# First layer's experts by segment, the router in two parts, fewer unread products, outputs turned a unit later

## What was changed

The tiles are normalized, transposed and copied in segment order instead of row order. The logits of one segment follow the transposes of the next, so they stand between them; the unread products ahead are 8 instead of 14. A shared unit takes a segment, and its addition to x is one instruction of 512 columns instead of four of 128. The sigmoid of all 16 tiles comes ahead of the shared units. The router runs twice: over the first segment's four tiles (26 steps spread over 8 shared units), then over the other 12 tiles (26 steps spread over the 16 expert units). `comb` is indexed in segment order. Ahead of the recurrence, 7 and 1 unread products stand instead of 16 and 2. In `attention` the outputs are turned one unit later.

```diff
+def layer_norm(nc, link, dst, src, stats, small, done, tiles=range(NT)):
+    for q, i in enumerate(tiles):
+        ins = nc.vector.bn_stats(stats[:, q, :], src[:, i, :])
...
+    ORDER = [i for c in range(SEGS) for i in seg_tiles(c)]
+    seg = [xT[:].rearrange("p (b t) -> p b t", b=B)[:, :, SEG * c:SEG * c + SEG] for c in range(SEGS)]
+    xv = x[:].rearrange("p (b c q) d -> p c b q d", b=B, q=SEG // P)
...
-                nc.scalar.copy(xT[:, CH * c:CH * c + CH], ps[c][:]).then_inc(xT_done, 1)
-            act.wait_ge(logit, 1)
+                nc.scalar.copy(seg[c], ps[c][:].rearrange("p (b t) -> p b t", b=B)).then_inc(xT_done, 1)
+            act.wait_ge(logit, SEGS)
...
-            for _ in range(14):
+            for _ in range(8):
                 nc.tensor.matmul(ps[6][:], ident[:], xT[:, 0:CH], start=True, stop=True)
-            turn_tiles(nc, pe, ps, xn, ident, xn_done, xT_ps)
+            def turn(c):
+                for q, i in enumerate(seg_tiles(c)):
+                    pe.wait_ge(xn_done, 4 * c + q + 1)
+                    nc.tensor.transpose(ps[c][:, P * q:P * q + P], xn[:, i, :], ident[:]).then_inc(xT_ps, 1)
+            def logits(c):
+                pe.wait_ge(xT_done, c + 1)
+                for q, i in enumerate(seg_tiles(c)):
+                    j = E0 * (4 * c + q)
+                    mm = nc.tensor.matmul(ps[7][:, j:j + E0], xT[:, P * i:P * i + P], rw[:], start=True, stop=True)
+                mm.then_inc(logit, 1)
+            turn(0)
             pe.wait_ge(ld_c, 32)
-            pe.wait_ge(xT_done, NC)
-            for i in range(NT):
-                mm = nc.tensor.matmul(ps[7][:, E0 * i:E0 * i + E0], xT[:, P * i:P * i + P], rw[:], start=True, stop=True)
-            mm.then_inc(logit, 1)
+            for c in range(1, SEGS):
+                turn(c)
+                logits(c - 1)
+            logits(SEGS - 1)
...
-                up(n, n % 2, wsh[:, n // NC], xT[:, CH * c:CH * c + CH])
+                up(n, n % 2, wsh[:, n // NC], seg[c])
...
+            ve.wait_ge(esig, 1)
+            link(nc.vector.tensor_scalar(flat(sc[:]), flat(sc[:]), 1.0, None, ALU.add))
+            link(nc.vector.reciprocal(flat(sc[:]), flat(sc[:])))
-            COMPARE, COUNT = 12, 20
-            ROUTER, PER_UNIT = COUNT + 11, 4
-            def router_step(k):
+            COMPARE, COUNT = 10, 18
+            ROUTER = COUNT + 8
+            def router_step(k, lo, n):
+                at = slice(lo, lo + n)
+                scores, v, mask, total, beats = sc[:, at], s[:, at], rk[:, at], tot[:, at], rank[:, at]
...
                 elif COMPARE <= k < COUNT:
                     j = 2 * (k - COMPARE)
-                    ins = compare(nc, s[:], rank, E0, range(j, j + 2))
+                    ins = compare(nc, v, beats, E0, range(j, j + 2))
...
-                elif COUNT <= k < COUNT + 4:
-                    i = 4 * (k - COUNT)
-                    ins = count(nc, rk[:], rank, E0, range(i, i + 4))
+                elif k == COUNT:
+                    link(count(nc, mask, beats, E0))
...
+            def shared(n):
                 ve.wait_ge(y_ps, n + 1)
                 ve.wait_ge(acc_done, n + 2)
-                for q, i in enumerate(tiles):
+                at_x = xv[:, n % NC]
+                nc.vector.scalar_tensor_tensor(out=at_x, in0=ps[4 + n % 2][:].rearrange("p (b q d) -> p b q d", b=B, d=D), scalar=0.5,
+                                               in1=at_x, op0=ALU.mult, op1=ALU.add).then_inc(acc_done, 1)
...
                 hidden(n + 1)
                 shared(n)
-                for k in range(PER_UNIT * n, min(PER_UNIT * n + PER_UNIT, ROUTER)):
-                    router_step(k)
+                for k in range(ROUTER * n // SHARED, ROUTER * (n + 1) // SHARED):
+                    router_step(k, 0, 4)
             for e in range(E0):
...
                 expert(e)
+                for k in range(ROUTER * e // E0, ROUTER * (e + 1) // E0):
+                    router_step(k, 4, NT - 4)
...
-            for _ in range(16):
+            for _ in range(7):
                 idle_product()
             for i in range(4):
                 pe.wait_ge(nx_done, i + 1)
                 nc.tensor.transpose(ps[0][:, P * i:P * i + P], nx[:, i, :], ident[:]).then_inc(nxT_ps, 1)
-            for _ in range(2):
-                idle_product()
+            idle_product()
...
-                                                   scalar=comb[:, tile, u:u + 1], in1=x[:, tile, :],
+                                                   scalar=comb[:, 4 * (c + 1) + i, u:u + 1], in1=x[:, tile, :],
...
-    g = (t - LAG - PV_LAG - 1) // UNITS - 1
-    return g if (t - LAG - PV_LAG - 1) % UNITS == 0 and 0 <= g < HALVES else None
+    g = (t - LAG - PV_LAG - 2) // UNITS - 1
+    return g if (t - LAG - PV_LAG - 2) % UNITS == 0 and 0 <= g < HALVES else None
...
-    for t in range(T_END + 2):
+    for t in range(T_END + 3):
```

More of the change, by code:

```diff
@@ L93, in ln_moments @@
         link(moments_step(nc, k, stats, small))
-def layer_norm(nc, link, dst, src, stats, small, done, n=NT):
-    for i in range(n):
-        ins = nc.vector.bn_stats(stats[:, i, :], src[:, i, :])
+def layer_norm(nc, link, dst, src, stats, small, done, tiles=range(NT)):
+    for q, i in enumerate(tiles):
+        ins = nc.vector.bn_stats(stats[:, q, :], src[:, i, :])
     link(ins)
     ln_moments(nc, link, stats, small)
-    for i in range(n):
-        nc.vector.tensor_scalar(dst[:, i, :], src[:, i, :], small[:, 0, i:i + 1], small[:, 1, i:i + 1],
+    for q, i in enumerate(tiles):
+        nc.vector.tensor_scalar(dst[:, i, :], src[:, i, :], small[:, 0, q:q + 1], small[:, 1, q:q + 1],
                                 ALU.subtract, ALU.mult).then_inc(done, 1)
@@ L383, in _ @@
             add_products(1)
[L386 to L390, removed]
 def grouped_experts(nc, own, a, m, ps):
@@ L418, in grouped_experts @@
     SHARED = NSH * NC
-    first = xT[:].rearrange("p (b t) -> p b t", b=B)[:, :, 0:SEG]
+    ORDER = [i for c in range(SEGS) for i in seg_tiles(c)]
+    seg = [xT[:].rearrange("p (b t) -> p b t", b=B)[:, :, SEG * c:SEG * c + SEG] for c in range(SEGS)]
+    xv = x[:].rearrange("p (b c q) d -> p c b q d", b=B, q=SEG // P)
+    first = seg[0]
     with nc.Block() as block:
@@ L506, in _ @@
             nc.vector.memset(rk[:], 0.0).then_inc(acc_done, 2)
-            layer_norm(nc, link, xn, x, stats, small, xn_done)
+            layer_norm(nc, link, xn, x, stats, small, xn_done, ORDER)
             flat = lambda t: t.rearrange("p i e -> p (i e)")
[L510 to L513, removed]
@@ L514, in _ @@
-            COMPARE, COUNT = 12, 20
-            ROUTER, PER_UNIT = COUNT + 11, 4
-            assert ROUTER <= PER_UNIT * SHARED
-            def router_step(k):
+            COMPARE, COUNT = 10, 18
[6 more added lines that the diff above has]
+                scores, v, mask, total, beats = sc[:, at], s[:, at], rk[:, at], tot[:, at], rank[:, at]
+                g = [gs[:, j, at] for j in range(6)]
+                v_g = flat(v).rearrange("p (ig q) -> p ig q", q=E0 // NG)
+                keep = g[4].rearrange("p i (g o) -> p (i g) o", o=1).broadcast_to([P, n * NG, E0 // NG])
+                mem = [flat(v).rearrange("p (i g q) -> p i g q", i=n, g=NG)[:, :, :, q] for q in range(4)]
@@ L520, in router_step @@
                 if k == 0:
-                    ve.wait_ge(esig, 1)
-                    link(nc.vector.tensor_scalar(flat(sc[:]), flat(sc[:]), 1.0, None, ALU.add))
+                    link(nc.vector.tensor_tensor(v, scores, bias[:].rearrange("p (o e) -> p o e", o=1).broadcast_to([P, n, E0]),
+                                                 ALU.add))
                 elif k == 1:
-                    link(nc.vector.reciprocal(flat(sc[:]), flat(sc[:])))
+                    nc.vector.tensor_tensor(g[0], mem[0], mem[1], ALU.add)
@@ L525, in router_step @@
+                    nc.vector.tensor_tensor(g[1], mem[2], mem[3], ALU.add)
+                    nc.vector.tensor_tensor(g[2], mem[0], mem[1], ALU.max)
+                    link(nc.vector.tensor_tensor(g[3], mem[2], mem[3], ALU.max))
                 elif k == 2:
-                    link(nc.vector.tensor_tensor(s[:], sc[:], bias[:].rearrange("p (o e) -> p o e", o=1).broadcast_to([P, NT, E0]),
-                                                 ALU.add))
+                    nc.vector.tensor_tensor(g[0], g[0], g[1], ALU.max)
@@ L528, in router_step @@
+                    link(nc.vector.tensor_tensor(g[4], g[2], g[3], ALU.add))
                 elif k == 3:
[L529 to L532, removed]
+                    link(nc.vector.tensor_tensor(g[0], g[0], g[4], ALU.max))
@@ L533, in router_step @@
                 elif k == 4:
-                    nc.vector.tensor_tensor(gs[:, 0], gs[:, 0], gs[:, 1], ALU.max)
-                    link(nc.vector.tensor_tensor(gs[:, 4], gs[:, 2], gs[:, 3], ALU.add))
+                    link(compare(nc, g[0], beats, NG, range(NG)))
                 elif k == 5:
```

(54 more changed lines are left out.)

## The program it belongs to

```python
x = x + gated_recurrence(layernorm(x), ...)
# first layer's experts: E = 16, groups NG = 4, TKG = 2, K = 4, two shared experts
logits = xn @ router_w.T
scores = sigmoid(logits);  s = scores + bias
group_score = top_k(s.reshape(-1, NG, E // NG), 2)[0].sum(-1)
masked = where(expert in the TKG best groups, s, -1.0)
topk_idx = top_k(masked, K)[1]
tw = take(scores, topk_idx);  tw = 2.5 * tw / (tw.sum(-1) + 1e-20)
routed = sum over e of combine[:, e] * (silu(xn @ gate_e) * (xn @ up_e)) @ down_e
x = x + routed + silu(xn @ sh_gate) * (xn @ sh_up) @ sh_down
# second layer: step over 1024 tokens, y_t = h_t C^T, layer norm of y
h_t = gelu(h_{t-1} @ A.T + layernorm(x)_t @ B.T)
x = x + layernorm(y) * gamma + beta
x = x + 0.3 * experts2(attention(layernorm(x)))
```

## Where the time went without the edit

| | |
|---|---|
| median of 3 runs | 1390.07 us (1386.63 to 1391.84) |
| profiled execution, its own time | 1389.21 us |
| its span in the trace | 1387.4 us, mean granted clock 0.986 |
| busy: PE, DVE, ACT | 1318.5, 870.5, 772.9 us |

### One profiled run, no edit

The page is one execution under the profiler, slowest core; times in us unless marked ns, Lnnn a source line. Parts: engine busy times, 40 slices in busy tenths (PEclk is TensorE's granted clock), DMA queues, the critical chain, the costliest instruction groups (busy, mean ns, idle before and its releaser), DMA issues. The chain is left out here.

```text
span 1387.4 us, 32694 instructions
## 1 busy us (share of the span) xinstructions
PE 1318.5 (95%) x12246; PEld 847.2 (61%) x12246; DVE 870.5 (63%) x2801; ACT 772.9 (56%) x3893; POOL 78.0 (6%) x130
## 2 busy tenths in 40 slices
PE   5798799999999999999999999799999999999998
PEld 3565467888788887888866666423333333336776
DVE  5894974555555554555544442788999999933333
ACT  3101123555555555555555555368989898994333
POOL 0360000000000000000000000310000000000000
PEclk9899999999999999999999999899999999998999
DMA  2001021001000000000000000000000000000001
GB/s 54 0 1 35 13 60 40 20 25 53 19 19 24 20 25 13 25 25 24 3 2 2 2 2 2 16 1 1 2 1 2 1 1 2 1 2 8 15 20 34
DMA packets 19128, 21.35 MB, mean 15 GB/s; under 512 B 3800, under 2 KB 17696, under 8 KB 18976
## 3 DMA queue, kind: packets, MB, share of 16 engines
q1 hardware_dynamic: 18144, 18.56, 4.7%
q10 hardware_dynamic: 832, 0.79, 0.2%
HBM read 18.29 MB, written 1.05 MB: 14 GB/s over the span
## 5 line engine op out<-in xcount | busy, mean ns | idle before, releaser
L794 PE MATMUL banks<-c_fill,c_A 128*128 128x320 f16 (+1 forms) x1760 | 422.4, 282 | 0.0
L1003 DVE TENSOR_TENSOR c_h<-c_hall,c_h 128x2 f16<-128x2 f32 x1024 | 164.1, 160 | 328.1 <-ACT c_hall L769 328.1
L767 ACT ACTIVATE c_h<-banks 128x2 f16<-128x2 f32 x1024 | 176.4, 172 | 278.8 <-PE banks L842 274.4
L1504 DVE TENSOR_REDUCE d_mx<-banks 128x2 f32<-128x1024 f32 x256 | 295.9, 1215 | 9.7 <-PE banks L1390 7.5
L1250 ACT ACTIVATE d_ex<-banks 128x512 f32<-128x512 f32 x512 | 269.2, 604 | 20.9 <-PE banks L1417 17.3
L845 PE MATMUL banks<-c_h,c_A 128*128 128x2 f16 x1024 | 181.7, 177 | 0.0
L809 PE MATMUL banks<-xT,wt 128*128 128x128 f32 x768 | 179.1, 315 | 0.0
L837 PE MATMUL banks<-c_h,c_A 128*128 128x2 f16 x1024 | 178.5, 174 | 0.0
L769 ACT ACTIVATE c_hall<-banks 128x2 f32<-128x2 f32 x1024 | 177.2, 173 | 0.0
L1430 PE MATMUL banks<-d_ex,d_vs 128*32 128x256 f32 x2048 | 163.2, 391 | 10.2 <-ACT d_ot L1256 10.1
L771 ACT ACTIVATE c_hq<-banks 128x2 f16<-128x2 f32 x1023 | 171.2, 167 | 0.0
(11 more groups left out here) (251 smaller groups left out, 1715.9 us busy)
## 6 DMA issues: line engine op xcount, KB each, us to landing
wt<-in_moe SPq DMA_DIRECT2D x64, 192.0 KB, 2.4
e_wt<-in_moe SPq DMA_DIRECT2D x8, 256.0 KB, 2.7
x<-in_x SPq DMA_DIRECT2D x4, 256.0 KB, 4.3
out_dram<-x SPq DMA_DIRECT2D x4, 256.0 KB, 2.3
d_sel<-in_sel SPq DMA_DIRECT2D x1, 768.0 KB, 5.8
wo_rep<-in_WoT ACTq DMA_DIRECT2D x8, 64.0 KB, 5.0
b_wsh<-in_moe SPq DMA_DIRECT2D x2, 192.0 KB, 3.1
ident<-in_ident ACTq DMA_DIRECT2D x1, 64.0 KB, 2.5
```

Source lines behind the costliest of these rows:

```text
L767: nc.scalar.activation(h1[:, s, :], guess(s), ACT.Gelu, scale=1.0 / ZSCALE).then_inc(h1_done, 1)
L794: nc.tensor.matmul(ps[6 - 2 * (s // HALF)][:, P:P + n], A12[:, 0, :], fill[:, 0:n], start=False, stop=True, skip_group_check=True)
L1504: nc.vector.tensor_reduce(mx[:, g % 2, kh, tile, 2 * heads:2 * heads + 2], banks[:, pair(use):pair(use) + 2, :], AX, ALU.max).then_inc(pai ...
```

## Measured

The edit saved 1.3% of the run time.

The changed kernel takes 1370.93 us (median of 4 runs, 1370.66 to 1371.9) against 1389.68 us (4 runs): a ratio of 0.9867, 95% interval 0.9853 to 0.9882. Its profiled span is 1368.8 us against 1387.4.

The account below looks back on a forecast made before the run. Two engines were taken to alternate as the limit between normalized tiles and recurrence. Start -5.4, shared units -8.7, experts +4, entry -8.3 and attention -2 sum to -20.4 us, all on the path: 1370 us, range 1362 to 1380.

Parts of the forecast that it names:

- Shared units: Between first shared product and second expert unit: with a quarter of the router, nine starts take about 26 us, gaining 8.7.
- Experts: Beside the experts: the router's other three quarters move there, TensorE waits where several steps share a unit; 4 us charged back.
- Start: At the layer's start: the first shared product starts at 123.8 instead of 129.22, a gain of 5.4 us.
- logits finish some 2 us after the last tile: At the layer's start: the change lets logits end about 2 us after the last normalized tile, written at 121.67 before.
- Entry into the recurrence: Ahead of the recurrence: seven products end at 212.35, so it starts at 213.9 instead of about 222.0; 8.3 us with transposes.
- the price of 0.87 us for an unread product: Ahead of the recurrence: seven unread products at 0.87 us each end at 212.35, when the input tiles are ready.
- Attention: In attention: VectorE waits 0.65 us at each turn, TensorE and ScalarE close behind; 2 us gained for fourteen.
- The other side: In the recurrence: half clock through a 256-step segment, 0.3 us more a step, 77 us, about 1447; chance of slower 0.04.

## Afterwards

### Why the prediction was right

The forecast was 1370 us by a sum of -20.4 over five terms; 1370.93 was measured, against 1389.68. The main causes are two. Eighteen unread products held up the recurrence: cutting the unread products alone, in the kernel before, shortened the way from the experts' end to the recurrence's first step from 16.78 to 8.64 us. And VectorE's router over 16 tiles held up the shared units: taking it back into one part, in the changed kernel, lengthened the nine unit starts from the first shared product to the second expert unit from 25.25 to 32.90 us. Most of this second gain was paid back beside the experts and ahead of the recurrence, so that kernel took 1374.94 us, only 4.0 more than the changed one. Term by term, with stages of the profiled executions:

- **Shared units, -8.7 forecast with a quarter of the router between them, -9.45 measured.** Right in mechanism and size. TensorE waited five times for VectorE there before, 7.2 us together, and not at all after. With a quarter of the tiles, a comparison costs 0.11 us instead of 0.24 (1.34 us for 12, 3.79 for 16), not a quarter, and that sufficed: TensorE starts a unit every 2.61 us with no wait between 131.0 and 149.3. The Trainium skill, VectorE: DVE Perf Modes, in the section on the TRN2 errata, says that a VectorE instruction that reads SBUF pays a fixed extra cost; these rows agree in direction, as a quarter of the elements takes about half the time.
- **Experts, +4 forecast for router steps that make TensorE wait, +4.74 measured.** Right, and for the reason given: the unit with the count of 12 tiles (3.35 us) stops TensorE for 2.14 us, and half clock follows up to about 190.7. With the count in three pieces, one to a unit, and the other steps spread anew, the stage took 44.89 us instead of 47.06, so the concentration is some 2.2 us of it. About 1.2 of these are clock: the changed kernel with all logits behind the transposes and the turn a unit earlier has the same stall (2.17 us) with whole clock behind it, and took 45.84. The rest of the +4.74, 2.57 us, was still there with the count in three: a wait of 1.00 us, and an idle TensorE for 3.42 us at the stage's end instead of 1.59, while VectorE finished the router. The net worth of splitting the router is thus about 2.6 us by stages (-7.65 in the nine starts, +3.66 in the experts, +1.44 ahead of the first step) and 4.0 by the medians.
- **Start, -5.4 forecast, -4.28 measured.** This is the time from the layer's first product to the first shared one. The step that was mis-sized is "logits finish some 2 us after the last tile": it took 3.27 us to the first shared product, and the last sixteen passes took 2.69 us, as the granted clock fell within them (0.70 from 122 to 123 us, 0.50 behind). At the 0.96 us of the eights before them they would have taken 1.92, so by this estimate the clock is some 0.8 of the 1.1 us missing. Fewer products alone gave nothing here (18.53 us against 18.49), as the clock fell to half soon after the logits began (6.58 us against 3.72); segment order with logits behind all transposes came to 16.49, logits amid the transposes to 14.21. But that last step was given back behind it: up to the recurrence's first step the two orders differ by 0.03 us.
- **Entry into the recurrence, -8.3 forecast, -6.69 measured.** The mis-sized step is the price of 0.87 us for an unread product: behind a TensorE idle time of 2.53 us the seven took 7.94 us, and the transposes behind them started 1.6 us after the tiles were ready. Where that idle time was 1.59 us, as in the kernel before with fewer products, they took 6.25 and the term was 8.14. The longer idle time is VectorE's tail, the last router steps of the second part.
- **Attention, -2 forecast, about -0.4 measured.** The wait of 0.65 us for each half's turned outputs was moved rather than removed: 0.39 us of it stand at the scores a unit earlier and 0.14 between that maximum and the turn's division, and a half takes 19.74 us instead of 19.77. The term put 0.14 us on each of fourteen halves, as TensorE and ScalarE are close behind VectorE; it was 0.03.
- **The other side, half clock through a whole segment of the recurrence, did not come.** Half clock was there for about 3 us among the unread products, and over by the first step; the recurrence took 661.86 us, 661.80 before. What a step costs at half clock, put at 0.3 us more, no run shows.

These terms give -16.1; forecast was -20.4. The other 2.5 us of the profiled difference were not forecast: 0.92 ahead of the layer and 1.55 behind attention, where the code is the same. In the last stage the router's 32 passes took 6.97 us before and 4.51 after, at a granted clock of 0.53 in 1256 to 1262 before and 0.75 in 1239 to 1245 after; up to the first down product it was 12.02 us before and 10.44 after. So the closeness of the total is in part luck. Why half clock falls where it does is not settled: two kernels with the same stall behind the count (2.14 and 2.17 us) differed in it, and a stage shortened by 2.2 us, with the count in three, made no faster kernel, as its profiled execution lost 1.27 us ahead of the layer and 2.67 in attention's stage, whose code is the same.

### What to carry to other kernels

Compute for the first consumer only what it reads, and move the rest to where the other engine is the limit, but add up the slack there first: 16 units with, by an estimate, 0.8 us of free VectorE each (a unit's 2.61 us less the 1.8 that VectorE was busy in one before) don't hold the some 16 us of router that its timeline adds up to. Place long instructions where TensorE has work left: in its stage the count in one piece cost 2.2 us more than in three. Count the products that keep an engine busy against what they wait for: a surplus ahead of a serial stage is pure time (8.14 us here), and a cut gave nothing where the useful products behind it then ran at half clock.

### What the runs showed of the hardware

- The same fourteen passes of unread products took 6.25 us behind a TensorE idle time of 1.59 us (two kernels) and 7.83 to 7.94 us behind 2.35, 2.53 and 3.42 us (three kernels); in the changed kernel the granted clock among them was 0.50 between 198 and 200 and 1.00 from 202 on. The Trainium skill, TensorE: Matmul & The Clock Gate, in the part on the clock gate, says that the throttled clock is the default and that activity releases it; the rows agree as to the direction.
- An idle time alone does not tell: behind stalls of 2.14 and 2.17 us at the same place one kernel fell to half clock for about 3 us, the other kept the whole clock. In the kernel before, the products ran on at whole clock behind a wait of 2.15 us (151.72) and at half clock behind one of 2.31 us (0.50 from 158 to 160).
- Code that no edit touched took 108.75 to 111.82 us ahead of the layer and 136.1 to 137.7 behind attention over the six kernels, and attention's stage, alike but for the turn, 364.4 to 367.5. Ahead of the layer the granted clock from 50 to 60 us was 0.84 in the shortest and 0.70 in the longest. So a gain of 2 us in one stage can't be read from the total of one execution.
